# Spreading the score columns as an fp32r part and its rest, with one-pass matmuls

### Which function is being tuned?

```python
for l in range(3):                                   # L0, the graph layers
    si = x @ attn_w[l, :d]
    sj = x @ attn_w[l, d:]
    scores = si[:, :, None] + sj[:, None, :] + attn_b[l]
    scores = jnp.where(scores >= 0, scores, 0.2 * scores)
    scores = jnp.where(mask, scores, -jnp.inf)
    attn = jax.nn.softmax(scores, axis=-1)
    agg = jnp.einsum('bij,bjd->bid', attn, x)
    h = layernorm(x + agg, g1[l], beta1[l])
    ff = jax.nn.gelu(h @ W1[l] + b1[l], approximate=False) @ W2[l] + b2[l]
    x = layernorm(h + ff, g2[l], beta2[l])
...
Wh = jnp.matmul(h, W)                                # L1, graph attention
e = _leaky((Wh @ a1)[:, :, None] + (Wh @ a2)[:, None, :])
e = jnp.where(adj > 0, e, -9e15)
attention = jax.nn.softmax(e, axis=1)
h_prime = jnp.einsum('bij,bjf->bif', attention, Wh)
return _leaky(h_prime)
```

### What was edited?

Each score column is first rounded to fp32r (`sj_parts[:, 0]`) and the rest is taken (`sj_parts[:, 1]`). Both are multiplied into the eye, which makes 512 columns in place of 256, and two fp32r matmuls add them up in PSUM in place of one fp32 matmul. The same is done for graph attention (`gsj`). The orders of the engines in a slot change too: on ScalarE, TensorE and VectorE, as the end of the diff shows.

```diff
--- before.py
+++ after.py
@@ -145,7 +145,8 @@
         adj_e = sb("adj_e", [P, T, nodes], BF16)
         mask = sb("mask", [P, BUFS, T, nodes], BF16)
         sc = sb("sc", [P, 2, 2 * T])
-        sj = sb("sj", [P, T, nodes])
+        sj_parts = sb("sj_parts", [P, 2, T], F32R)
+        sj = sb("sj", [P, 2 * T, nodes], F32R)
         ss = sb("ss", [P, T, nodes])
         ex = sb("ex", [P, T, nodes])
         pw = sb("pw", [P, T, P])
@@ -173,7 +174,8 @@
         col_rows = adj_t[0:NCOL, :, :].rearrange("p t n -> p (t n)").bitcast(F32)[:, 0:P]
         m01 = sb("m01", [P, T, P], BF16)
         gsc = sb("gsc", [P, 2 * T])
-        gsj = sb("gsj", [P, T, nodes])
+        gsj_parts = sb("gsj_parts", [P, 2, T], F32R)
+        gsj = sb("gsj", [P, 2 * T, nodes], F32R)
         gss = sb("gss", [P, T, nodes])
         gex = sb("gex", [P, T, nodes])
         gpw = sb("gpw", [P, T, P])
@@ -204,11 +206,11 @@
         names = """table_ready col_rows_in rows_in more_rows_in beta_in gain_in gw_in
             adj_a_in adj_t_in ident_ready consts_ready zeros_ready cols_turned cols_ready eyes_ready hb_ready
             split_hi split_lo mask_edges mask_ready
-            scores_in sj_ready pairs_done pairs_summed pairs_leaky max_done shifted exp_done sums_done sum_inverse
+            scores_in sj_high sj_split sj_ready pairs_done pairs_summed pairs_leaky max_done shifted exp_done sums_done sum_inverse
             half_inverse probs_done probs_turned
             probs_ready mix_done z_turned ht_ready htl_ready h_scaled h_ready
             hid_done gelu_done gl_ready mlp2_done ff_done ff_added x_scaled x_ready
-            wa_col_ready wa_turned wa_ready u_added gscores_in gsj_ready m01_ready gpairs_done gpairs_summed gleaky
+            wa_col_ready wa_turned wa_ready u_added gscores_in gsj_high gsj_split gsj_ready m01_ready gpairs_done gpairs_summed gleaky
             gmax_done gshifted gexp_done gsums_done gsum_inverse ghalf_inverse gprobs
             au_done ut_ready gmix_done gmix_scaled gmix_leaky out_added""".split()
         S = {n: sem(n) for n in names}
@@ -406,9 +408,16 @@
                     pool.wait_ge(S["gscores_in"], upto_gat(n, 2))
                     if group_of(n) >= 1:
                         pool.wait_ge(S["gpairs_done"], upto_gat(n) - 1)
+                    if group_of(n) >= 1:
+                        pool.wait_ge(S["gsj_ready"], upto_gat(n) - 1)
+                    pool.tensor_copy(gsj_parts[:, 0], gsc[:, 0:T]).then_inc(S["gsj_high"], 1)
+                    pool.wait_ge(S["gsj_high"], upto_gat(n))
+                    pool.tensor_tensor(gsj_parts[:, 1], gsc[:, 0:T], gsj_parts[:, 0].bitcast(F32),
+                                       ALU.subtract).then_inc(S["gsj_split"], 1)
+                    pool.wait_ge(S["gsj_split"], upto_gat(n))
                     pool.tensor_tensor(gsj[:, :, :], eye[:].rearrange("p (o n) -> p o n", o=1).broadcast_to(
-                        [P, T, nodes]), gsc[:, 0:T].rearrange("p (t o) -> p t o", o=1).broadcast_to(
-                            [P, T, nodes]), ALU.mult).then_inc(S["gsj_ready"], 1)
+                        [P, 2 * T, nodes]), gsj_parts[:, :, :].bitcast(F32).rearrange("p c (t o) -> p (c t) o", o=1).broadcast_to(
+                            [P, 2 * T, nodes]), ALU.mult).then_inc(S["gsj_ready"], 1)
 
                 def probabilities():
                     if j.score is None:
@@ -437,9 +446,16 @@
                     pool.wait_ge(S["scores_in"], upto(j.score, 2))
                     if j.score >= 1:
                         pool.wait_ge(S["pairs_done"], upto(j.score - 1))
+                    if j.score >= 1:
+                        pool.wait_ge(S["sj_ready"], upto(j.score - 1))
+                    pool.tensor_copy(sj_parts[:, 0], sc[:, j.score % 2, T:2 * T]).then_inc(S["sj_high"], 1)
+                    pool.wait_ge(S["sj_high"], upto(j.score))
+                    pool.tensor_tensor(sj_parts[:, 1], sc[:, j.score % 2, T:2 * T], sj_parts[:, 0].bitcast(F32),
+                                       ALU.subtract).then_inc(S["sj_split"], 1)
+                    pool.wait_ge(S["sj_split"], upto(j.score))
                     pool.tensor_tensor(sj[:, :, :], eye[:].rearrange("p (o n) -> p o n", o=1).broadcast_to(
-                        [P, T, nodes]), sc[:, j.score % 2, T:2 * T].rearrange("p (t o) -> p t o", o=1).broadcast_to(
-                            [P, T, nodes]), ALU.mult).then_inc(S["sj_ready"], 1)
+                        [P, 2 * T, nodes]), sj_parts[:, :, :].bitcast(F32).rearrange("p c (t o) -> p (c t) o", o=1).broadcast_to(
+                            [P, 2 * T, nodes]), ALU.mult).then_inc(S["sj_ready"], 1)
 
                 def x_bias():
                     if j.norm is None:
@@ -671,10 +687,10 @@
                     exps()
                     next_gelu()
                     continue
+                gelus(1)
+                gelus(2)
                 split_high()
-                gelus(1)
                 ut_out()
-                gelus(2)
                 gelus(3)
                 mlp_norm()
                 gelus(4)
@@ -685,12 +701,12 @@
                 turned_rows(1)
                 gelus(7)
                 gat_exp()
+                gat_scaled()
                 wa_out()
+                u_norm()
                 exps()
-                u_norm()
-                gat_scaled()
+                out_norm(j.gat_out)
                 next_gelu()
-                out_norm(j.gat_out)
 
 
         @block.tensor
@@ -794,8 +810,10 @@
                     pe.wait_ge(S["m01_ready"], upto_gat(j.gat_soft, per_tile))
                     for t in range(T):
                         pe.matmul(gpairs[:, t], m01[:, t], eye_b[:], start=(t == 0), stop=False, skip_group_check=True)
-                    a = pe.matmul(gpairs.rearrange("p t n -> p (t n)"), same_graph[:], gsj[:, :, :].rearrange(
-                        "p t n -> p (t n)"), start=False, stop=True, skip_group_check=True)
+                    for c in range(2):
+                        a = pe.matmul(gpairs.rearrange("p t n -> p (t n)"), same_graph[:].bitcast(F32R),
+                                      gsj[:, c * T:(c + 1) * T].rearrange("p t n -> p (t n)"), start=False, stop=(c == 1),
+                                      skip_group_check=True)
                     a.then_inc(S["gpairs_done"], 1)
 
                 def wu():
@@ -884,8 +902,9 @@
                         pe.wait_ge(S["pairs_summed"], upto(before.score))
                     if before.gat_wh is not None:
                         pe.wait_ge(S["gmix_leaky"], upto_gat(before.gat_wh, 2))
-                    pe.matmul(pairs.rearrange("p t n -> p (t n)"), same_graph[:], sj[:, :, :].rearrange(
-                        "p t n -> p (t n)"), start=True, stop=False)
+                    for c in range(2):
+                        pe.matmul(pairs.rearrange("p t n -> p (t n)"), same_graph[:].bitcast(F32R),
+                                  sj[:, c * T:(c + 1) * T].rearrange("p t n -> p (t n)"), start=(c == 0), stop=False)
                     if layer_of(j.score) == 0:
                         pe.wait_ge(S["mask_ready"], upto_gat(j.score))
                     pe.matmul(pairs.rearrange("p t n -> p (t n)"), ident_b[:], mask[:, buf_of(j.score)].rearrange(
@@ -912,10 +931,10 @@
                 mixing()
                 second_half(1)
                 first_half(4)
+                pair_spread()
                 second_half(2)
-                pair_spread()
+                wa_turn()
                 first_half(5)
-                wa_turn()
                 first_half(6)
                 z_turn()
                 gat_pairs()
@@ -1214,8 +1233,8 @@
                 if j.tail:
                     mlp_sum(0)
                     mlp_sum(1)
+                    mlp_statistics()
                     edges()
-                    mlp_statistics()
                     u_statistics()
                     gat_shift()
                     x_gain()
@@ -1255,9 +1274,9 @@
                 second_pair()
                 mix_statistics()
                 out_statistics()
-                gl_part(3)
                 edges()
                 wa_columns()
+                gl_part(3)
                 x_gain()
                 gl_part(4)
                 softmax_shift()
@@ -1272,8 +1291,8 @@
                 gat_leaky()
                 next_pair_scores(0, 1)
                 gat_sums()
+                gat_scores()
                 new_mask()
-                gat_scores()
                 softmax_sums(j.score)
                 next_first()
 
```

### What does the profiler show before the change?

How to read it: one execution, slowest core, us unless ns; L and a number is a source line. 1 busy time by engine, 2 the same in 40 slices (tenths; PEclk the granted TensorE clock), 3 DMA queues, 4 the chain that set the end, 5 groups by cost and what they waited for, 6 DMA issues and landing times. The chain is left out here.

```text
span 1461.7 us, 25231 instructions
## 1 busy us (share of the span) xinstructions
PE 1379.6 (94%) x8629; PEld 1227.8 (84%) x8629; DVE 1175.4 (80%) x3477; ACT 1046.1 (72%) x1703; POOL 718.4 (49%) x634
## 2 busy tenths in 40 slices
PE   3999999999999999999999999999999999999964
PEld 2788899888989898887888989898898988889853
DVE  5888777788797887879888797888979788796785
ACT  3688677786687777767777687776767777786644
POOL 1443544546543554455545443655455445445544
PEclk9999999999999999999999999999999999999998
DMA  7201000011000000111100000001100000020001
GB/s 248 62 30 33 1 1 1 1 48 40 15 19 1 16 4 1 52 33 47 37 1 19 1 19 2 30 23 47 52 19 19 1 1 19 1 62 1 29 10 60
DMA packets 47981, 40.57 MB, mean 28 GB/s; under 512 B 18120, under 2 KB 46060, under 8 KB 47852
## 3 DMA queue, kind: packets, MB, share of 16 engines
q1 hardware_dynamic: 47852, 38.95, 8.7%
HBM read 30.56 MB, written 8.39 MB: 27 GB/s over the span
## 5 line engine op out<-in xcount | busy, mean ns | idle before, releaser
L539 ACT ACTIVATE gh<-hid,cols 128x512 fp32r<-128x512 f32 x384 | 265.3, 691 | 312.8 <-PE hid L714 309.7
L722 PE MATMUL ff<-w2h,gh 128*128 128x256 f32 x1536 | 453.4, 295 | 0.0
L726 PE MATMUL ff<-w2h,gl 128*128 128x256 f32 x1536 | 434.9, 283 | 0.0
L724 PE MATMUL ff<-w2l,gh 128*128 128x256 f32 x1536 | 433.1, 282 | 0.0
L712 PE MATMUL hid<-hth,w1h 128*128 128x512 f32 x768 | 314.1, 409 | 29.6 <-DVE htl L1211 11.8
L988 DVE TENSOR_TENSOR gl<-hid,gh 128x512 fp32r<-128x512 f32 x336 | 229.4, 685 | 118.1 <-ACT hid L540 113.2
L714 PE MATMUL hid<-hth,w1l 128*128 128x512 f32 x768 | 304.2, 396 | 0.0
L713 PE MATMUL hid<-htl,w1h 128*128 128x512 f32 x768 | 303.7, 395 | 0.0
L722 PEld LDWEIGHTS ff<-w2h,gh 128*128 128x128 f32 x1536 | 290.1, 189 | 7.8
L724 PEld LDWEIGHTS ff<-w2l,gh 128*128 128x128 f32 x1536 | 289.9, 189 | 7.2
L726 PEld LDWEIGHTS ff<-w2h,gl 128*128 128x128 f32 x1536 | 289.3, 188 | 0.0
(11 more groups left out here) (118 smaller groups left out, 2360.9 us busy)
## 6 DMA issues: line engine op xcount, KB each, us to landing
u<-in_x_dram SPq DMA_DIRECT2D x16, 512.0 KB, 4.4
out_dram<-u SPq DMA_DIRECT2D x16, 512.0 KB, 2.9
xb<-in_x_dram SPq DMA_DIRECT2D x15, 512.0 KB, 3.8
u<-in_L_gnn_W_dram SPq DMA_DIRECT2D x3, 1024.0 KB, 5.9
wh<-in_L_gnn_W_dram SPq DMA_DIRECT2D x3, 1024.0 KB, 6.0
adj_a<-in_adj_dram SPq DMA_DIRECT2D x16, 128.0 KB, 2.6
adj_t<-in_adj_dram SPq DMA_DIRECT2D x16, 128.0 KB, 2.3
g_row<-in_L_gnn_g_dram SPq DMA_DIRECT2D x2, 384.0 KB, 9.2
```

What stands on the lines that cost most here:

```text
L539: act.activation(gh[:, m % 4], hid[:, m % 2], ACT.Gelu, bias=cols[:, c:c + 1])
L722: pe.matmul(ff[:, t], gh[:, m % 4, n], w2h[:, l, m], start=(m == 0 and t % 2 == 0), stop=False, skip_group_check=True)
L724: pe.matmul(ff[:, t], gh[:, m % 4, n], w2l[:, l, m], start=False, stop=False, skip_group_check=True)
L726: a = pe.matmul(ff[:, t], gl[:, m % 4, n], w2h[:, l, m], start=False, stop=(m == M - 1), skip_group_check=True)
```

### What were the times without the change?

| | |
|---|---|
| median of 3 | 1462.35 us (1462.16 to 1462.95) |
| profiled execution | 1463.45 us, span 1461.7 us |
| TensorE matmul (PE) | 1379.6 us busy, 94% |
| VectorE (DVE) | 1175.4 us, 80% |
| ScalarE (ACT) | 1046.1 us, 72% |
| GpSimd (POOL) | 718.4 us, 49% |
| granted TensorE clock | 0.989 |

### What happened to the run time?

The kernel now needs 0.63% more time.

The changed kernel takes 1471.8 us (median of four, 1470.67 to 1472.3) against 1462.26 us before: a ratio of 1.0063, 95% interval 1.0046 to 1.0081. It is slower by about 9.5 us, where 1454 us was forecast.

A forecast was written before the change was run, and what follows sets the result against it. The prediction took TensorE, busy 94% of the span, to set the end. It summed 1462.35 - 12.2 (TensorE saving) + 2 (GpSimd) + 2 (swallowed by waits) = about 1454 us, 1445 to 1463 in 8 of 10 cases.

The forecast's parts named there:

- The two-pass matmul holds TensorE for 0.43 us and two one-pass ones for 0.24 us.: Score-column spread on TensorE: two fp32 passes hold it 0.43 us, two fp32r matmuls about 0.24 us, saving 0.19 us.
- All 64 savings of 0.19 us count, less 2 us, so about 10 of 12.2 us.: TensorE: 48 calls plus 16 for graph attention save 12.2 us; waits for ScalarE or VectorE swallow 2 us.
- GpSimd's added work lies mostly in its idle time; 2 us.: GpSimd, 49% busy: spread from 613 ns to 1.2 us, small operations about 1.0 us more per call; charged 2 us.
- TensorE sets the end, as it is busy for 94%.: Whole span: TensorE, busy 94%, sets the end; before first-layer matmuls it idles 29.6 us in all.
- The reorderings are about even.: GELU parts ahead of the copy of `ut`, output norm ahead of the next job's first GELU: taken as even.
- The strongest way to slower: ScalarE: output norm's 2.4 us before first GELU in 16 slots, TensorE waits half, +19 us, about 1473 us; slower 0.12.
- That the terms can be summed.: Whole kernel: the saving and both charges were added to the time before, 1462.35 - 12.2 + 2 + 2 = about 1454 us.

The follow-up runs named there:

- the split alone: Kernel before plus rounding and remainder of the score columns, longer GpSimd spreads and one-pass matmuls, every engine's order as before: 1472.23 us, ratio 1.0063.
- the orders alone: Kernel before plus all reorderings on ScalarE, TensorE and VectorE, with the two-pass fp32 matmul and the short spread kept: 1467.04 us, ratio 1.0025.

### Why was the prediction wrong?

**The main cause of the loss is the work that the split adds on GpSimd.** In the kernel before, with that work alone added and the old two-pass matmul kept, the time rose from 1462.7 to 1477.59 us, by 14.9 us (ratio 1.0085 to 1.0115). GpSimd is busy only 52% of the span, but its place in the chain is fixed, and each spread grew by 0.97 us from start to start (429.16 - 427.62 = 1.54 us with the split, 427.89 - 427.32 = 0.57 us before). The traces show two ways from there to TensorE:

- *Behind the spreads stand the deviation and the bias of the mixing norm.* In the slots that carry both spreads GpSimd had idled only 0.24 us before the deviation, so 1.68 us of 1.94 became delay there. ScalarE's mixing norm began 1.14 us later than before, counted from VectorE's mark at the start of the slot, and waited 1.22 us where it had waited for nothing.
- *GpSimd's longer instructions hold up VectorE.* VectorE's mean of the mixing norm, a tile of 4 columns, took 0.49 us where it had taken 0.17 us, and ended 0.02 to 0.03 us after GpSimd's spread, in 22 of its 48 times with the split alone and in none before. In the nine slots that carry both the u norm and the output norm this accounts for the whole loss of the split: 2.9 us on this operation, 2.87 us in those slots, with the mixing norm on ScalarE in time. In the slots with both spreads the graph-attention mask was held up too (0.60 to 1.40 us), and VectorE reached the low half of the turned rows, for which TensorE waits, about 0.66 us later without having waited since.

Moving only the graph-attention spread behind the deviation brought 5 of about 9 us back (1472.23 to 1467.06 us), with the same work on every engine. It relieves both ways at once in those slots and neither of the nine slots with both norms. No run takes one way alone, so their shares in the slots with both spreads stay open.

Step by step:

- *The two-pass matmul holds TensorE for 0.43 us and two one-pass ones for 0.24 us.* Right: the matmul behind the pair starts 0.24 us after the first of it.
- *All 64 savings of 0.19 us count, less 2 us, so about 10 of 12.2 us.* Mis-sized. With GpSimd's added work in both kernels, the one-pass matmuls take the ratio from 1.0100 to 1.0063, so about 5.4 us by the medians (each ratio has an interval of 0.0015 to either side), and 2.9 us between the two profiled executions (1475.0 and 1472.1 us). The slots say where: 24 slots outside the two crowded kinds got 4.2 us shorter (from +2.43 to -1.79), 0.18 us each, while the nine with both norms and the nine with both spreads did not change by 0.1 us. The end of the kernel lost 1.5 us. Where TensorE waits for a chain on the other engines, a shorter matmul lengthens the wait. The prediction said this and then charged 2 us for it, where it takes more than half of 12.2 us.
- *GpSimd's added work lies mostly in its idle time; 2 us.* This is the step that turned the sign. Its size was right, about 1.0 us a call against 0.97 us measured; its price was 14.9 us, not 2. The forecast named the mixing deviation, 2 us later where both spreads fall in one slot (1.68 us measured), and did not follow it: the idle share of an engine (49% busy) was read in place of the 0.24 us that it idles before this one stage. That a longer instruction on GpSimd makes VectorE's longer was not in it at all.
- *TensorE sets the end, as it is busy for 94%.* Misleading. The matmul rows show 94% in every kernel here, from 1461.7 to 1475.0 us of span. The Trainium skill, Perfetto Trace Analysis, section "Identifying the Most-Contended Engine", says that the busy share of matmuls is "not a good measure of how close you are to roofline". The traces agree: a matmul shown as 0.28 us long starts 0.12 us after the one before it. With GpSimd's work alone the same matmuls even show 1387.6 us busy in place of 1379.6: where the wait for the late low half pulled two starts apart from 0.13 to 0.38 us in a slot with both spreads, only 0.09 us of it shows as idle.
- *The reorderings are about even.* Wrong by a smaller amount, and not free of the first cause. With the orders alone the kernel took 1467.04 us, 3.5 us more; with only the end of ScalarE's slot changed, 1470.83 us, 7.3 us more, nearly all of it in the nine slots that carry both norms. There the first GELU of the next job comes behind the output norm, and in the changed kernel TensorE's wait for its low half grew from 0.46 to 1.30 us. The strongest way to slower that the prediction named was this one, at 1473 us. That this lies close to the time measured is luck: it charged 1.2 us in each of 16 slots, where about 0.84 us in nine was measured, and it left the split a gain. With the output norm put back the changed kernel still took 1471.72 us.
- *That the terms can be summed.* The loss of the split (8.7 us) and that of the orders (3.5 us) come to 12.2 us, the change to 9.5 us. GpSimd starts its part of the next slot before the wait that the norms cause, so that wait gives GpSimd time that its longer spreads need. The mixing norm waits 0.77 us in the changed kernel and 1.65 us once the output norm is put back. Putting the output norm back thus brought nothing (1471.8 to 1471.72 us); leaving out the split brought about 6 us (the orders alone: 3.5 us of loss in place of 9.5).

Open: the changed kernel with both mended, the output norm behind the GELU and the graph-attention spread behind the deviation, was not tried. Nor was GpSimd's spread moved away from VectorE's mean of the mixing norm, which would show what that way costs. The granted clock was 0.983 to 0.989 over the profiled executions without order in the times: the split alone had 0.989 as before and was slow.

### What carries over to other kernels?

Before you give a stage more work on an idle engine, look at the row of the stage behind it: how long the engine idled there, and who waits for what comes next. Look too at what VectorE runs beside it: here its small operations ended with GpSimd's long ones. A saving on the busiest engine counts only in the stretches where that engine sets the pace, so divide the trace into its kinds of slots and multiply by the number of those. When undoing a delay that a run has shown brings nothing, look one slot on for a second chain that was hidden behind it.

### What did the runs show of the hardware?

Twice the columns on GpSimd did not take twice the time: 613 ns for 256 columns, 1045 ns for 512. The cast and the subtraction of 4 columns took 188 to 214 ns, and the next instruction started some 0.27 us after the start of each.

A small operation of VectorE can be stretched by one of GpSimd's. Beside the mean of the mixing norm (0.17 to 0.49 us, above) it is seen in the kernel before: VectorE negates the mean of the MLP's norm while GpSimd's bias sum runs until 425.89 us. The timelines of VectorE, then of GpSimd:

```profile
424.99 0.92 DVE L965 TENSOR_SCALAR nmean_mlp<-mv_mlp 128x4 f32<-128x4 f32 x1
```

```profile
423.51 2.38 POOL L484 TENSOR_TENSOR xb<-xb,hb_row 128x1024 f32<-128x1024 f32 x1
```

In the changed kernel, where GpSimd's sum ended at 426.40 us, the same operation started at 426.33 and took 0.17 us:

```profile
426.33 0.17 DVE L984 TENSOR_SCALAR nmean_mlp<-mv_mlp 128x4 f32<-128x4 f32 x1
```

The 0.92 us ends within 0.02 us of GpSimd's own end. The Trainium skill, SBUF — State Buffer, section "Who interferes with whom", says that the two engines share one pair of SBUF ports as an exclusive lock: when a VectorE instruction uses both of its port pairs, as `tensor_scalar` can, the engine that issued second is blocked to the end of the other's instruction. The rows agree: in both cases GpSimd's instruction had started first.
